# Self attention on eight cores: who copies the transposed rests of every second step

## Chip, cores and metric

The kernel runs as one program on the 8 cores of one Trainium2 chip. The metric is the device time in microseconds of the slowest core.

## What is computed

One block of a perceiver: cross attention of 256 latents to 4096 context rows, self attention over the latents, and a mixture of 16 experts (the best 4 of them) and a shared one. The change lies in self attention, with 16 heads of width 16 and 256 latents per batch:

```python
Q, K, V = circulant(x, wq), circulant(x, wk), circulant(x, wv)      # reshaped to 16 heads of width 16
attn_logits = jnp.einsum('bqhd,bkhd->bhqk', Q, K) * scale
attn_weights = jax.nn.softmax(attn_logits, axis=-1)
out_heads = jnp.einsum('bhqk,bkhd->bqhd', attn_weights, V)
out = circulant(out_merge, wo_c, wo_b)
```

Two cores share a batch. Each takes 128 of its 256 latents as queries and all 256 as keys.

## The kernel before

The program has three blocks one after the other: cross attention, self attention, the mixture. Within a block each engine has its own list of instructions, written in the order in which it runs them, and semaphores tie the lists together. All engines meet between the blocks.

The core of self attention is a loop over 8 steps of two heads (STEPS = 8). A step g passes through these stations:

- **scores(g)**, L1291, TensorE: six matmuls into one of three PSUM banks a_psS, 128 queries x 2 heads x 256 keys.
- **max(g)**, L1223, VectorE: one tensor_reduce over 128x512 gives the negated row maxima nmx.
- **exp(g)**, L1157, ScalarE: two activations (one per head) from a_psS into PM, with row sums.
- **rest(g)**, L1127, GpSimd: PM minus its upper 16 bits, into PL (float16).
- **turn(g)**, L1307 and L1308, TensorE: eight matmuls with an identity transpose the upper halves into a_psH and the rests into a_psL. Each of these has two banks, by g % 2.
- **H(g)**, L1230, VectorE: a_psH to PT_hi, 128x512, bf16. **L(g)**, L1166, ScalarE: a_psL to PT_lo, 128x512, float16. Both also wait until pv(g-2) has read the same buffer.
- **pv(g)**, L1318 and L1320, TensorE: sixteen matmuls with V into a_psO.

TensorE runs, in its iteration g: scores(g), turn(g-3), pv(g-5). In the first four iterations it fills in with keep_busy matmuls (L966). VectorE runs max(g), then H(g-3). ScalarE runs exp(g), then L(g-3). So turn(g) needs rest(g), H(g-2) and L(g-2), and pv(g) needs H(g) and L(g). The loop ends with iterations 8 to 10 without scores. In this tail ScalarE also runs two pieces of the experts' weight conversion (`experts.high`, L1420) and VectorE their counterparts (`experts.low`, L1425): ScalarE in the order L(5), high, L(6), high, L(7); VectorE H(5), H(6), low, H(7), low.

Behind the loop, VectorE takes the reciprocal of the row sums, copies a_psO (L1245), adds, scales and writes `merged`. TensorE transposes and projects it, VectorE adds it to x, and the mixture's block begins with the statistics of x (f_stats, L986).

Of the kernel before, what the change touches and what calls it, by code (L numbers as in the profile page):

```python
# [1019 lines left out]
def self_attention(nc, ins, xs, ident, weights, experts):  # L1020


    with ExitStack() as ctx:
# [3 lines left out]
        def sem(name):  # L1027
            return ctx.enter_context(nc.semaphore("sa_" + name))
# [58 lines left out]
        probs_turned = sem("probs_turned")  # L1087
        heads_copied = sem("heads_copied")
        rests_copied = sem("rests_copied")
        pv = sem("pv")  # L1090
        o_step = sem("o_step")
        o_ready = sem("o_ready")
# [37 lines left out]
        @block.scalar  # L1130
        def _(act):
            act.wait_ge(ln_step, 4)
            nc.scalar.activation(work[1][:, :], work[0][:, :], ACT.Sqrt).then_inc(root_ready, 1)

            nc.scalar.activation(a_spare[:, 0:1], ident[:, 0:1], ACT.Exp)
            experts.high(nc, act, 9, 3)
            for c in range(DC):
                act.wait_ge(turned, c + 1)
                nc.scalar.copy(YT[:, c, :], psH[:, c, 0:NLAT]).then_inc(turned_copied, 1)
            for i in range(2):  # L1140
                experts.high(nc, act, 10, i)
            act.wait_ge(weights.loaded, weights.LOADS)
            for u, (w, oc) in enumerate(QK_UNITS):
                act.wait_ge(qk_proj, u + 1)
                nc.scalar.activation(QK_OUT[w][0][:, oc, :], psS[:, 1 + u % 2, 0:QK_COLS[w]], ACT.Identity,
                                     bias=qk_bias[:, w, oc:oc + 1]).then_inc(qk_hi, 1)
            for r in range(IH):
                act.wait_ge(v_proj, r + 1)
                nc.scalar.copy(V[:, r, :, 0:ADH], psL[:, r, 0:D].rearrange("p (h d) -> p h d", h=AH)).then_inc(v_hi, 1)

            def exp_step(g):
                act.wait_ge(nmx_ready, g + 1)
                if g >= BUFS:
                    act.wait_ge(probs_turned, g - BUFS + 1)
                for i in range(2):
                    cols = slice(i * NLAT, (i + 1) * NLAT)
                    last = nc.scalar.activation(PM[:, g % BUFS, cols], psS[:, g % SBUFS, cols], ACT.Exp,  # L1157
                                                bias=nmx[:, g, i:i + 1],
                                                accum_out=den[:, 2 * g + i:2 * g + i + 1])
                last.then_inc(probs, 1)  # L1160

            def copy_step(g):
                act.wait_ge(probs_turned, g + 1)
                if g >= 2:
                    act.wait_ge(pv, g - 1)
                nc.scalar.copy(PT_lo[:, g % 2, :], psL[:, g % 2, :]).then_inc(rests_copied, 1)  # L1166

            for g in range(STEPS + TURN_LAG):
                if g < STEPS:
                    exp_step(g)  # L1170
                if g >= TURN_LAG:
                    copy_step(g - TURN_LAG)
                if STEPS <= g < STEPS + 2:
                    experts.high(nc, act, 10, 2 + g - STEPS)

            nc.scalar.activation(a_spare[:, 0:1], ident[:, 0:1], ACT.Sqrt)
            act.wait_ge(o_turned, 1)
            nc.scalar.copy(MT[:, :, :], psH[:, 0, 0:DC * OWN].rearrange("p (c n) -> p c n", c=DC)).then_inc(o_copied, 1)
            for i in range(2):
                experts.high(nc, act, 11, i)  # L1180

        @block.vector
        def _(dve):
            steps = [0]

            def link(ins):
                steps[0] += 1
                ins.then_inc(ln_step, 1)
                dve.wait_ge(ln_step, steps[0])

            normalize_rows(nc, dve, link, root_ready, xs, IH, stats, mean, work, rstd, Y, y_ready)

            dve.wait_ge(consts, 3)
            nc.vector.tensor_reduce(side_mask[:, :], head_mask[:, :].rearrange("p (r s) -> p s r", s=SIDES), AX.X,
                                    ALU.add).then_inc(side_ready, 1)
            dve.wait_ge(side_ready, 1)
            nc.vector.tensor_scalar(side_mask[:, :], side_mask[:, :], A_SCALE, None, ALU.mult).then_inc(side_ready, 1)
            dve.wait_ge(side_ready, 2)
            experts.low(nc, dve, 9, 3)
            for i in range(2):  # L1200
                experts.low(nc, dve, 10, i)
            dve.wait_ge(weights.loaded, weights.LOADS)
            for u, (w, oc) in enumerate(QK_UNITS):
                dve.wait_ge(qk_hi, u + 1)
                nc.vector.scalar_tensor_tensor(QK_OUT[w][1][:, oc, :], psS[:, 1 + u % 2, 0:QK_COLS[w]], qk_bias[:, w, oc:oc + 1],
                                               QK_OUT[w][0][:, oc, :], ALU.add, ALU.subtract).then_inc(qk_lo, 1)
                if w == 0:

                    dve.wait_ge(qk_lo, u + 1)
                    for part in range(2):  # L1210
                        for side in range(SIDES):
                            last = nc.vector.tensor_scalar(QM[part][:, oc, side, :], Q[part][:, oc, :],
                                                           side_mask[:, side:side + 1], None, ALU.mult)
                    last.then_inc(q_masked, 1)

            def value_step(r):
                dve.wait_ge(v_hi, r + 1)
                nc.vector.tensor_tensor(V[:, r, :, ADH:], psL[:, r, 0:D].rearrange("p (h d) -> p h d", h=AH),
                                        V[:, r, :, 0:ADH], ALU.subtract).then_inc(v_lo, 1)

            def head_step(g):
                dve.wait_ge(scores, g + 1)
                nc.vector.tensor_reduce(nmx[:, g, :], psS[:, g % SBUFS, :].rearrange("p (i n) -> p i n", i=2), AX.X,  # L1223
                                        ALU.max, negate=True).then_inc(nmx_ready, 1)

            def copy_step(g):
                dve.wait_ge(probs_turned, g + 1)
                if g >= 2:
                    dve.wait_ge(pv, g - 1)
                nc.vector.tensor_copy(PT_hi[:, g % 2, :], psH[:, g % 2, :]).then_inc(heads_copied, 1)  # L1230

            for g in range(STEPS + TURN_LAG):
                if g < STEPS:
                    head_step(g)
                if g < IH:
                    value_step(g)
                if g >= TURN_LAG:
                    copy_step(g - TURN_LAG)
                if g > STEPS:
                    experts.low(nc, dve, 10, 1 + g - STEPS)  # L1240

            dve.wait_ge(probs, STEPS)
            nc.vector.reciprocal(rden[:, :], den[:, :]).then_inc(o_step, 1)
            dve.wait_ge(pv, STEPS)
            nc.vector.tensor_copy(o_sum[:, :, :], acc[:, :, 0:ADH]).then_inc(o_step, 1)  # L1245
            dve.wait_ge(o_step, 2)
            nc.vector.tensor_tensor(o_sum[:, :, :], acc[:, :, ADH:], o_sum[:, :, :], ALU.add).then_inc(o_step, 1)
            dve.wait_ge(o_step, 3)
            nc.vector.tensor_tensor(o_sum[:, :, :], o_sum[:, :, :], rden[:, :].unsqueeze(2).broadcast_to([P, AH, ADH]),
                                    ALU.mult).then_inc(o_step, 1)  # L1250
            dve.wait_ge(o_step, 4)
            nc.vector.tensor_tensor(merged[:, :], o_sum[:, :, :].rearrange("p h d -> p (h d)"), v_bias[:, :],
                                    ALU.add).then_inc(o_ready, 1)
            for i in range(2):
                experts.low(nc, dve, 11, i)
            dve.wait_ge(xb_ready, 1)
            dve.wait_ge(o_proj, 1)
            nc.vector.tensor_tensor(xs[:, 0, :], psS[:, 1, 0:D], xb[:, :], ALU.add).then_inc(x_done, 1)

        @block.tensor  # L1260
        def _(pe):
# [18 lines left out]
            def score_step(g):  # L1280
# [11 lines left out]
                                                K[kk][rows, oc, :], start=(m == 0), stop=(m == len(TERMS) - 1))  # L1292
                last.then_inc(scores, 1)

            def turn_step(g):
                if g == 0:

# [2 lines left out]
                pe.wait_ge(rests, g + 1)  # L1300
                if g >= 2:
                    pe.wait_ge(heads_copied, g - 1)
                    pe.wait_ge(rests_copied, g - 1)
                heads = PM[:, g % BUFS, :].bitcast(BF16)
                for a in range(0, 2 * NLAT, P):
                    to = slice(a, a + P)
# [3 lines left out]

            def pv_step(g):
                pe.wait_ge(heads_copied, g + 1)
                pe.wait_ge(rests_copied, g + 1)
                for i in range(2):
                    h = 2 * g + i
                    for t in range(IH):
# [426 lines left out]
```

## Time and profile before

| | us |
|---|---|
| median of 3 runs | 593.8 |
| lowest and highest | 592.45, 594.4 |
| the profiled execution, its own time | 598.34 |
| its span on the slowest core, core 1 | 596.6 |
| spans of the eight cores | 589.2 to 596.6 |
| busy on core 1: TensorE, VectorE, ScalarE, GpSimd | 557.6, 476.1, 404.5, 183.8 |

Times of the trace are counted from the start of each core's span. The profiled execution's own time is 1.74 us above its span, which is what lies around the first and last instruction. A bracket at the end of a row gives the idle time of the engine before the row's first instruction and who released it.

### The profile page before, as it was taken

To read this page: it belongs to the slowest core of one execution; us is meant where nothing else is said; L and a number is where in the kernel's file an instruction comes from. 1 tells how busy PE (TensorE), PEld (TensorE's weight loads), DVE (VectorE), ACT (ScalarE), POOL (GpSimd) and SP (SyncE) were. 2 spreads that over 40 slices of the span, in tenths; PEclk is the share of its full clock that TensorE was granted. 3 is DMA by queue.
4 is the path that set the end of the run, shared out by engine and by line. 5 is a ranking of instruction groups with operands and counts; after the bars stand their busy time and mean duration, and the time that the engine had idled before them with its cause. 6 is when DMAs were issued, how large, how long until landed. Compare 5 with 4: busy or idle time off the path is not lost. (4 is left out here: it accounts for less than half of the span.)

```text
span 596.6 us, 16441 instructions; the slowest of 8 cores (589.2 to 596.6 us)
## 1 busy us (share of the span) xinstructions
PE 557.6 (93%) x6614; PEld 428.2 (72%) x6614; DVE 476.1 (80%) x715; ACT 404.5 (68%) x815; POOL 183.8 (31%) x237
## 2 busy tenths in 40 slices
PE   0579999999999999999999999999999999997897
PEld 0445688579867975797589768966896689655796
DVE  5998878878886987798779786988798869777775
ACT  6795676668566856785578567756775677566664
POOL 1104610561065006600650174027303720123123
PEclk9879999999999999999999999999999999999999
DMA  8925521552155115411650264035202655080000
GB/s 196 253 37 121 134 66 28 121 117 57 33 120 116 55 40 127 103 55 42 141 116 25 56 145 120 13 74 131 56 2 67 147 161 185 15 251 2 2 2 10
DMA packets 48491, 52.87 MB, mean 89 GB/s; under 512 B 7584, under 2 KB 35616, under 8 KB 47904
## 3 DMA queue, kind: packets, MB, share of 16 engines
q1 hardware_dynamic: 48416, 51.83, 34.9%
q8 instruction: 52, 0.85, 0.6%
q14 instruction: 23, 0.19, 0.1%
HBM read 23.36 MB, written 0.13 MB: 39 GB/s over the span
## 5 line engine op out<-in xcount | busy, mean ns | idle before, releaser
L680 DVE TENSOR_TENSOR PL<-PR 128x1024 f16<-128x1024 f32 x136 | 166.3, 1228 | 38.3 <-ACT PR L509 37.1
L667 DVE TENSOR_REDUCE maxes<-psS 128x2 f32<-128x1024 f32 x128 | 150.7, 1219 | 35.9 <-PE psS L832 35.9
L509 ACT ACTIVATE PR<-psS 128x1024 f32<-128x1024 f32 x136 | 139.7, 1027 | 42.4 <-PE psS L844 42.3
L388 POOL TENSOR_TENSOR K_lo<-Kf,K_hi 128x512 f16<-128x512 f32 x56 | 64.7, 1155 | 252.9 <-ACT Kf L475 230.6
L395 POOL TENSOR_TENSOR VP<-Vf,VP 128x256 f16<-128x256 f32 x136 | 92.2, 678 | 46.7 <-ACT VP L502 34.9
L747 PE MATMUL psV<-Wqkv_hi,W_mid 128*128 128x128 f16 x1088 | 99.6, 224 | 0.3
L747 PEld LDWEIGHTS psV<-Wqkv_hi,W_mid 128*128 128x128 f16 x1088 | 76.5, 100 | 18.0 <-issue 5.0
L855 PE MATMUL psK<-VP,PR 128*128 128x129 f16 x1088 | 84.8, 221 | 0.9 <-ACT PR L509 0.9
L844 PE MATMUL psS<-QA,KS 128*128 128x256 f16 x544 | 82.6, 275 | 0.7
L844 PE MATMUL psS<-QB,KU 65*128 65x256 f16 x544 | 80.8, 273 | 0.0
L855 PEld LDWEIGHTS psK<-VP,PR 128*128 128x128 bf16 x1088 | 71.5, 98 | 7.4 <-ACT PR L509 3.0
L747 PE MATMUL psV<-Wqkv_lo,W_mid 128*128 128x128 f16 x544 | 76.6, 224 | 0.0
L471 ACT ACTIVATE K_hi<-psK 128x512 f16<-128x512 f32 (+1 forms) x56 | 31.7, 567 | 55.2 <-PE psK L747 55.2
L501 ACT ACTIVATE Vf<-psV 128x256 f32<-128x256 f32 x136 | 53.2, 391 | 22.7 <-PE psV L747 21.3
L844 PEld LDWEIGHTS psS<-QB,KU 65*128 65x128 f16 x544 | 52.7, 97 | 6.7
L866 PE MATMUL psK<-VP,PL 128*128 128x65 f16 x1088 | 55.7, 194 | 0.6 <-DVE PL L680 0.6
L747 PE MATMUL psK<-W_mid,Wqkv_hi 128*128 128x512 f16 (+1 forms) x224 | 55.7, 372 | 0.0
L502 ACT ACTIVATE VP<-psV 128x256 f16<-128x256 f32 x136 | 54.3, 399 | 0.0
L844 PEld LDWEIGHTS psS<-QA,KS 128*128 128x128 f16 x544 | 44.2, 98 | 7.0 <-issue 1.8
L866 PEld LDWEIGHTS psK<-VP,PL 128*128 128x128 f16 x1088 | 46.3, 98 | 2.6 <-DVE PL L680 0.9
L832 PE MATMUL psS<-K_hi,Q_hi 64*128 64x512 f16 (+1 forms) x288 | 43.4, 380 | 0.5 <-DVE K_lo L649 0.5
L747 PEld LDWEIGHTS psV<-Wqkv_lo,W_mid 128*128 128x128 f16 x544 | 43.0, 100 | 0.0
(274 smaller groups left out, 730.8 us busy)
## 6 DMA issues: line engine op xcount, KB each, us to landing
KS<-K_hi SPq DMA_DIRECT2D x64, 128.0 KB, 2.3
KS<-K_lo SPq DMA_DIRECT2D x64, 128.0 KB, 2.4
KU<-K_hi SPq DMA_DIRECT2D x64, 128.0 KB, 2.4
W_early<-in_experts SPq DMA_DIRECT2D x6, 768.0 KB, 6.0
W_mid<-in_experts SPq DMA_DIRECT2D x6, 768.0 KB, 12.1
W_early<-in_ctx SPq DMA_DIRECT2D x4, 1024.0 KB, 10.5
W_late<-in_experts SPq DMA_DIRECT2D x5, 768.0 KB, 12.0
Wqkv_raw<-in_L_xattn_Wkv SPq DMA_DIRECT2D x16, 128.0 KB, 3.0
```

What stands on the lines that cost most here:

```text
L388: nc.gpsimd.tensor_tensor(K_lo[:, slot, cols], Kf[:, u % 2, 0:unit_width(u)], K_hi[:, slot, cols], ALU.subtract).then_inc(k_lo2, 1)
L395: nc.gpsimd.tensor_tensor(vflat[:, ds(s * 4, 4), XDH + 1:VW], Vf[:, s % 2, :].rearrange("p (t d) -> p t d", d=XDH), vflat[:, ds(s * 4, 4), ...
L501: nc.scalar.activation(Vf[:, s % 2, :], bank, ACT.Copy, scale=KV_DOWN)
L502: nc.scalar.activation(vflat[:, ds(s * 4, 4), 0:XDH], bank.rearrange("p (t d) -> p t d", d=XDH), ACT.Copy, scale=KV_DOWN).then_inc(v_hi, 1)
L509: nc.scalar.activation(PR[:, buf, :], psS[:, buf, :], ACT.Exp, scale=S_SCALE).then_inc(probs, 1)
L667: nc.vector.tensor_reduce(maxes[:, u, 2 * i:2 * i + 2], guesses[:, 2 * i:2 * i + 2, :], AX.X, ALU.max).then_inc(guess_read, 1)
L680: nc.vector.tensor_tensor(PL[:, buf, :], PR[:, buf, :], hi, ALU.subtract).then_inc(rest, 1)
L747: last = nc.tensor.matmul(out, w, m, start=(i == 0), stop=(i == len(pairs) - 1))
L832: last = nc.tensor.matmul(out, Q_hi[rows, i * P:(i + 1) * P], K_hi[rows, slot, cols], start=True, stop=True)
L844: last = nc.tensor.matmul(out, k, q, start=(part == 0 and t == 0), stop=(part == 1), skip_group_check=True)
L855: nc.tensor.matmul(acc[:, h, i, 0:VW], hi[:, 2 * a + 1:2 * (a + P):2], vflat[:, ds(s * 4 + t * 2 + h, 1), :], start=s < 1 and t == 0 and i ...
L866: last = nc.tensor.matmul(acc[:, h, i, 0:XDH + 1], PL[:, buf, a:a + P], vflat[:, ds(s * 4 + t * 2 + h, 1), 0:XDH + 1], start=False, stop=F ...
```

## The change

VectorE, not ScalarE, makes the copies L(1), L(3), L(5) and L(7), each directly behind H of the same step. They count on a semaphore of their own. ScalarE keeps its two waits at every step. TensorE's waits for L choose the semaphore by the step's parity.

```diff
+        rests_copied_dve = sem("rests_copied_dve")
@@ ScalarE, copy_step(g)
                 act.wait_ge(probs_turned, g + 1)
                 if g >= 2:
                     act.wait_ge(pv, g - 1)
-                nc.scalar.copy(PT_lo[:, g % 2, :], psL[:, g % 2, :]).then_inc(rests_copied, 1)
+                if g % 2 == 0:
+                    nc.scalar.copy(PT_lo[:, 0, :], psL[:, 0, :]).then_inc(rests_copied, 1)
@@ VectorE, copy_step(g)
                 nc.vector.tensor_copy(PT_hi[:, g % 2, :], psH[:, g % 2, :]).then_inc(heads_copied, 1)
+                if g % 2 == 1:
+                    nc.vector.tensor_copy(PT_lo[:, 1, :], psL[:, 1, :]).then_inc(rests_copied_dve, 1)
@@ TensorE
+            def wait_rests_copied(g):
+
+                pe.wait_ge(rests_copied_dve if g % 2 else rests_copied, g // 2 + 1)
+
@@ turn_step(g)
                     pe.wait_ge(heads_copied, g - 1)
-                    pe.wait_ge(rests_copied, g - 1)
+                    wait_rests_copied(g - 2)
@@ pv_step(g)
                 pe.wait_ge(heads_copied, g + 1)
-                pe.wait_ge(rests_copied, g + 1)
+                wait_rests_copied(g)
```

## Rows read from the trace of the kernel before

**Rows 1.** The page, its head and its first part: busy time by engine, core 1.

```profile
span 596.6 us, 16441 instructions; the slowest of 8 cores (589.2 to 596.6 us)
PE 557.6 (93%) x6614; PEld 428.2 (72%) x6614; DVE 476.1 (80%) x715; ACT 404.5 (68%) x815; POOL 183.8 (31%) x237
```

**Rows 2.** A stretch of core 1: us; busy (count) PE, PEld, DVE, ACT, POOL; clock; DMA.

```profile
528.00:546.00 18.00, 16.21 (x193) 11.37 (x191) 13.50 (x24) 14.83 (x45) 8.32 (x8) 1.00 0.37 111
```

**Rows 3.** The chain that ended last, in order of time: start, us, what.

```profile
550.35 0.44 DVE f_stats L986
...
593.97 0.48 DVE x_out L1597
```

**Rows 4.** TensorE's timeline on core 1: start, us, instruction.

```profile
539.90 0.23 PE L1307 MATMUL a_psH<-ident_b,PM 128*128 128x128 bf16 x1
...
540.88 0.22 PE L1307 MATMUL a_psH<-ident_b,PM 128*128 128x128 bf16 x1 [0.17 <-ACT PT_lo L1166]
...
542.38 0.22 PE L1307 MATMUL a_psH<-ident_b,PM 128*128 128x128 bf16 x1 [0.71 <-ACT PT_lo L1166]
...
543.02 0.22 PE L1307 MATMUL a_psH<-ident_b,PM 128*128 128x128 bf16 x1
...
544.02 0.19 PE L1318 MATMUL a_psO<-V,PT_hi 128*128 128x32 f16 x1 [0.21 <-DVE PT_hi L1230]
...
545.09 0.19 PE L1318 MATMUL a_psO<-V,PT_hi 128*128 128x32 f16 x1 [0.70 <-DVE PT_hi L1230]
```

**Rows 5.** VectorE's timeline on core 1.

```profile
536.26 0.69 DVE L1230 CAST PT_hi<-a_psH 128x512 bf16<-128x512 f32 x1 [0.29 <-PE a_psL L1308]
537.02 0.69 DVE L1223 TENSOR_REDUCE nmx<-a_psS 128x2 f32<-128x512 f32 x1
...
539.32 0.69 DVE L1230 CAST PT_hi<-a_psH 128x512 bf16<-128x512 f32 x1
540.01 0.69 DVE L1223 TENSOR_REDUCE nmx<-a_psS 128x2 f32<-128x512 f32 x1
...
543.27 0.69 DVE L1230 CAST PT_hi<-a_psH 128x512 bf16<-128x512 f32 x1 [0.81 <-PE a_psO L1320]
543.88 0.55 DVE L1425 SCALAR_TENSOR_TENSOR W_mid<-W_mid 128x384 f16<-128x384 f32 x1
544.35 0.68 DVE L1230 CAST PT_hi<-a_psH 128x512 bf16<-128x512 f32 x1
544.95 0.55 DVE L1425 SCALAR_TENSOR_TENSOR W_mid<-W_mid 128x384 f16<-128x384 f32 x1
...
545.58 0.36 DVE L1245 COPY a_o_sum<-a_psO 128x256 f32<-128x256 f32 x1
```

**Rows 6.** ScalarE's timeline on core 1.

```profile
537.74 0.47 ACT L1157 ACTIVATE PM<-a_psS,nmx 128x256 f32<-128x256 f32 x1 [0.24 <-DVE nmx L1223]
...
538.66 0.58 ACT L1166 CAST PT_lo<-a_psL 128x512 f16<-128x512 f32 x1
539.24 0.47 ACT L1157 ACTIVATE PM<-a_psS,nmx 128x256 f32<-128x256 f32 x1
...
540.73 0.48 ACT L1157 ACTIVATE PM<-a_psS,nmx 128x256 f32<-128x256 f32 x1
...
541.65 1.07 ACT L1166 CAST PT_lo<-a_psL 128x512 f16<-128x512 f32 x2
...
544.20 0.59 ACT L1166 CAST PT_lo<-a_psL 128x512 f16<-128x512 f32 x1
544.80 1.28 ACT L1176 ACT_TABLE_LOAD   x1
```

**Rows 7.** GpSimd's timeline on core 1: rest(7), the last of eight.

```profile
541.83 1.04 POOL L1127 TENSOR_TENSOR a_PL<-PM 128x512 f16<-128x512 f32 x1 [0.46 <-ACT PM L1157]
```

**Rows 8.** One microsecond on core 4, columns as in rows 2, granted clock third from last.

```profile
541.00:542.00 1.00, 1.00 (x3) 0.38 (x2) 0.50 (x2) 0.00 (x0) 0.00 (x0) 0.50 0.00 0
```

**Rows 9.** VectorE's timeline on core 4: from the loop's end to the mixture.

```profile
539.80 0.36 DVE L1245 COPY a_o_sum<-a_psO 128x256 f32<-128x256 f32 x1
...
545.16 0.43 DVE L986 BATCH_NORM_STATS2 f_stats<-xs 128x6 f32<-128x256 f32 x1 [0.32 <-PEq L1023]
```

## The prediction

> **What bounds the kernel now.** I start with the page. The slowest core's span is 596.6 us, and TensorE is busy for 93% of it [rows 1]. That is an average over three blocks and says nothing of self attention, so I go to the stretch in which its loop runs. There, in 18.00 us, TensorE is busy 16.21 (filling matmuls included), ScalarE 14.83, VectorE 13.50 and GpSimd 8.32 [rows 2]. No engine leads by much, so the order of the instructions decides. The chain that ended last reaches back only to the mixture's first instruction at 550.35, because all engines meet there [rows 3]. Whatever the loop takes longer is handed on whole: nothing in that chain waits for something that started earlier, and its last row starts at 593.97.
>
> The timelines show what the loop waits for, in two stretches. In the steady part everything ties. From turn(4) at 539.90 to turn(5) at 540.88 [rows 4] only 0.17 us is a wait, for L(3). ScalarE takes 1.49 to 1.50 us from exp(5) to exp(6) and to exp(7): 0.92 for the exps and 0.58 for the copy (537.74, 538.66, 539.24, 540.73) [rows 6]. But max(7) runs from 540.01 to 540.70 [rows 5], so exp(7) was also just released by VectorE. In the tail TensorE waits. Turn(6) at 542.38 waited 0.71 us for L(4), which ScalarE could begin only behind exp(7), at 541.65 [rows 4, 6]. Pv(6) waited 0.21 and pv(7) 0.70 for H(6) and H(7) [rows 4].
>
> **The change, worked out.** It takes four copies of 0.58 us off ScalarE [rows 6] and puts four on VectorE. The trace of before has no VectorE copy of a_psL to float16. The nearest row is the same shape from PSUM with a 16-bit output, H, at 0.69 us [rows 5]. I bound it by 0.58 (ScalarE's own time for this copy) and 1.04 (GpSimd's for the same number of elements [rows 7]), and take 0.69. What matters for the queue is the step from one start to the next where the second is not waiting: H(6) at 543.27 to the next instruction at 543.88 is 0.61, H(7) to its successor 0.60 [rows 5]. I take 0.61. That is +0.61 us of VectorE for each pair H, L.
>
> Now I replay the loop with these steps. H(1) at 536.26 is unchanged. L(1) starts at 536.87 and max(5) at 537.48, where it started at 537.02: +0.46. Exp(5) moves from 537.74 to 538.21, L(2) on ScalarE to 539.12, and exp(6) to 539.70, from 539.24. VectorE meanwhile: H(2) 538.09, max(6) 538.70, H(3) 539.32 (as before; it waits for pv(1)), L(3) 539.93, max(7) 540.54 instead of 540.01. It ends at 541.23, exp(7) starts at 541.27 instead of 540.73, and L(4) behind it at 542.18 instead of 541.65: **+0.53**. ScalarE stands idle for 0.66 us ahead of exp(7), from 540.61: the time it was relieved of turns into a wait for VectorE.
>
> For TensorE, turn(4) needs L(2), ready at 539.70 + 0.12 = 539.82 (0.12 is what lies between L(4)'s end, 541.65 + 0.58, and turn(6) to within some hundredths). It stays at 539.90, with 0.08 to spare. Turn(5) needs L(3), which ends at 540.62, so its wait of 0.17 shrinks to almost nothing. That gain is lost at once, since turn(6) needs L(4): 542.91 instead of 542.38. GpSimd's rest(7) follows exp(7), moves from 541.83 to 542.36 and ends at 543.40, ahead of turn(7) at 543.55. H(5), L(5) (542.37 to 543.06) and H(4) fit into gaps.
>
> In the tail H(6) waits for pv(4) and goes from 543.27 to 543.80, H(7) from 544.35 to 544.88 behind the weight piece. Before, L(7) ran on ScalarE at 544.20, beside H(7). Now it stands behind H(7) on VectorE: 545.49 to 546.18. Pv(7) needs both, and goes from 545.09 to 546.24. That is **another +0.61, or 0.62 with rounding**. Queued behind L(7) on VectorE are the last weight piece, the reciprocal and the copy of a_psO. They end together with pv(7), so the copy goes from 545.58 to 546.73.
>
> The sum is 0.53 + 0.62 = **+1.15 us**. The edits at nothing: the relief of ScalarE in the tail (its table load at 544.80 ends at 546.08, and TensorE's transposed output is not there until after `merged`; if that cover were gone it would cost at most the 1.28), the parity waits (same count of waits), and the two waits ScalarE keeps at odd steps (turn(3) and pv(1) are past before exp(7)). No DMA is moved. With the bounds: at 0.58 per copy the step is 0.11 shorter behind each of L(1), L(3) and L(7), so +0.82; at 1.04 the step is about 0.96, L(1) and L(3) each push the next maximum by 0.35 more, and L(7) pv(7) by 0.35, so about +2.2.
>
> One rule weighs here. The row shows that VectorE starts the next instruction 0.61 us after one that lasts 0.69 [rows 5]. The Trainium skill, "VectorE: DVE Perf Modes", section "The DRAIN you can't avoid", says that the next operation does not start until the pipe is empty, and adds that one that is not held starts earlier. By the first half alone the sum would be 1.95; by the second it is the 1.15 above. The trace is with the second.
>
> **Rivals.**
> *The full step.* L on VectorE is followed only after its whole 0.69. Replayed so: max(5) 537.64, exp(5) 538.37, exp(6) 539.86, max(7) 541.09, exp(7) 541.82 (+1.09), pv(7) about +1.95. The time is 595.75. Against it are the 0.60 and 0.61 of two rows. Chance 0.07.
> *Only the tail counts.* If the delay of the maxima is absorbed (a max(5) that VectorE starts with less distance, an L(4) that gets done sooner), L(7) alone costs 0.6: 594.4. Against it: turn(6) had no reserve, it waited 0.71 for L(4). Chance 0.15.
> *The clock falls.* TensorE's gaps in the tail grow from 0.71 to about 1.2 us. On core 4 the granted clock is 0.50 (1.2 GHz) behind this tail [rows 8], and from the copy of a_psO to the mixture that core takes 5.36 us [rows 9] where core 1 takes 4.77 at the full 2.4 GHz [rows 3, 5]: 0.59 more. If it now happens on the slowest core, the sum is 1.74: 595.55. What TensorE did before was a run of short bursts with gaps below a microsecond. The Trainium skill, "TensorE: Matmul & The Clock Gate", section "A second HAM failure mode: psum-queue depth-cycling", describes a clock that swings when the engine idles briefly between groups of matmuls; core 4's fall fits that. Chance 0.22.
> *The other side: ScalarE sets the pace.* If VectorE's extra copies hid in its idle time, TensorE would shed the waits for ScalarE, 0.17 + 0.71 = 0.88 us, and the time would be 592.9. It decides at max(7): this holds if it still starts at 540.01. For that L(3) would have to fit between H(3) at 539.32 and 540.01, where the difference of 0.69 is just H itself [rows 5]. Chance 0.04.
>
> **How the numbers follow.** My forecast, +1.15, has a chance of 0.52. The sum is made against the profiled execution's own 598.34, which becomes 599.5; this stands 4.5 above the median of the runs, 593.8. A part of a microsecond in a fixed order moves both alike, so the median becomes 594.95, or 595.0. This is +0.2%. A measurement of this kernel tells about 0.3% (1.8 us) from no change; the three runs alone spread over 1.95. So the forecast reads as no change. Slower by over 0.3% takes a shift of over 1.8: the full step with the clock, the upper bound of the copy's cost, or the forecast plus the spread of the runs, in all 0.22. Faster by over 0.3% has no mechanism (the best case gives 0.9 us) and only the spread: 0.03. Range, for 8 times in 10: from the best case at 592.9 to the dear copy's +2.2 and half of the spread above it, 1.0: 592.9 to 597.0. Were it not for the rivals, the forecast's own range would be 594.2 to 595.9.
>
> **What the changed profile would show.** L1166 on ScalarE four times and four VectorE casts into PT_lo at about 0.69, with 0.61 from start to start. Max(5) starts 1.2 us behind H(1), not 0.76. ScalarE waits some 0.7 us for nmx ahead of exp(7). TensorE's wait ahead of turn(6) grows from 0.71 to about 1.2, and pv(7) waits about 1.3, with the VectorE copy into PT_lo as its releaser. From H(1) to the copy of a_psO it is 10.47 us instead of 9.32. Wrong it would be if max(5) came no later, if pv(7) followed H(7) directly, if the clock fell inside the loop, or if the mixture's part, which is the same code, differed by more than the loop does.

## The result, and the profile after

The changed kernel takes 596.26 us (median of 22 runs) where the kernel before takes 593.81 (22 runs). The ratio is 1.0043, with a 95% interval from 1.0033 to 1.0053, which is 2.5 us. It is slower, by more than the 0.3% that the prediction called no change; it had expected its own +1.15 us to read as no change and gave a slowdown of over 0.3% a chance of 0.22. The forecast was 595.0. The measured time lies in the stated range of 592.9 to 597.0, the direction of the sum was right, and its size was less than half of what was measured. (Ratios leave out runs in which one die was disturbed.)

The mixture's part was not alike in the two profiled executions. In the one of before, TensorE ran at a granted clock of about 0.88 for 12 us of it; in the one of after, at 1.00. From the mixture's first instruction to the end of the span it is 46.2 to 47.4 us on the cores of the one, and 45.0 to 45.2 us on all cores of the other eleven profiles, before_filled below among them. So the spans of these two executions (596.6 and 595.0 us on the slowest core) say nothing of the change. All twelve profiles of this study are therefore compared on the stretch from H(1) to the mixture's first instruction.

First the order of the instructions. This is VectorE's timeline on core 4 of the changed kernel, a core on which the clock held until some 1.5 us before the copy of a_psO, and whose loop is as long as where it held throughout. H is L1232 here, L on VectorE L1234, the maximum L1225:

```profile
530.72 0.69 DVE L1232 CAST PT_hi<-a_psH 128x512 bf16<-128x512 f32 x1 [0.29 <-PE a_psL L1316]
531.33 0.68 DVE L1234 CAST PT_lo<-a_psL 128x512 f16<-128x512 f32 x1
531.93 0.68 DVE L1225 TENSOR_REDUCE nmx<-a_psS 128x2 f32<-128x512 f32 x1
...
533.78 0.69 DVE L1232 CAST PT_hi<-a_psH 128x512 bf16<-128x512 f32 x1
534.39 0.68 DVE L1234 CAST PT_lo<-a_psL 128x512 f16<-128x512 f32 x1
534.99 0.68 DVE L1225 TENSOR_REDUCE nmx<-a_psS 128x2 f32<-128x512 f32 x1
...
538.38 0.69 DVE L1232 CAST PT_hi<-a_psH 128x512 bf16<-128x512 f32 x1 [0.92 <-PE a_psO L1328]
...
539.45 0.69 DVE L1232 CAST PT_hi<-a_psH 128x512 bf16<-128x512 f32 x1
540.05 0.68 DVE L1234 CAST PT_lo<-a_psL 128x512 f16<-128x512 f32 x1
...
541.28 0.42 DVE L1249 COPY a_o_sum<-a_psO 128x256 f32<-128x256 f32 x1
...
547.81 0.43 DVE L986 BATCH_NORM_STATS2 f_stats<-xs 128x6 f32<-128x256 f32 x1 [0.32 <-PEq L1023]
```

Max(5) starts 1.21 us behind H(1), where it was 0.76 [rows 5]. Max(7) starts 1.21 us behind H(3), where it was 0.69. The copy of a_psO starts 10.56 us behind H(1), where it was 9.32. The VectorE copies last 0.68 us and the next instruction starts 0.60 behind. Then the mixture: it starts 6.53 us behind the copy of a_psO, where it was 4.77 on core 1 [rows 3, 5] and 5.36 on core 4 [rows 9]. The change moves no instruction in this stretch.

ScalarE's timeline on the same core, exp(5), exp(6), exp(7) and L(4):

```profile
532.69 0.47 ACT L1158 ACTIVATE PM<-a_psS,nmx 128x256 f32<-128x256 f32 x1 [1.21 <-PE a_psL L1316]
...
534.07 0.49 ACT L1158 ACTIVATE PM<-a_psS,nmx 128x256 f32<-128x256 f32 x1
...
535.84 0.47 ACT L1158 ACTIVATE PM<-a_psS,nmx 128x256 f32<-128x256 f32 x1 [0.73 <-PE a_psL L1316]
...
536.75 0.58 ACT L1168 CAST PT_lo<-a_psL 128x512 f16<-128x512 f32 x1
```

ScalarE is now idle for 0.73 us ahead of exp(7). The releaser that the row names, TensorE's transposes, had long been done: max(7) ends at 534.99 + 0.68 = 535.67. But from there to exp(7) it is 0.17 us. Before, it was 0.03 (540.01 + 0.69 to 540.73) [rows 5, 6]. This 0.14 was not in the sum.

TensorE's waits on core 4, turn(6) and pv(7), with pv(6) between:

```profile
537.48 0.22 PE L1315 MATMUL a_psH<-ident_b,PM 128*128 128x128 bf16 x1 [1.47 <-ACT PT_lo L1168]
...
539.12 0.19 PE L1326 MATMUL a_psO<-V,PT_hi 128*128 128x32 f16 x1 [0.21 <-DVE PT_hi L1232]
540.88 0.18 PE L1326 MATMUL a_psO<-V,PT_hi 128*128 128x32 f16 x1 [1.39 <-DVE PT_lo L1234]
541.09 2.72 PE L966 MATMUL a_psS<-W_first 128*128 128x512 f16 x6
543.61 0.63 PE L1350 MATMUL a_psH<-ident,merged 128*128 128x128 f32 x2
```

Against 0.71 and 0.70 before [rows 4] the two waits are twice as long. The releaser of pv(7) is L(7) on VectorE, as forecast. The last two rows are the filling behind the loop, six matmuls, and the transposes of `merged` behind it. VectorE has written `merged` at 543.07; TensorE gets to it 0.54 us later, because the six matmuls take 2.72 us. In the kernel before, on core 1, they took 1.46, and TensorE then waited 0.61 us for `merged`:

```profile
545.30 1.46 PE L966 MATMUL a_psS<-W_first 128*128 128x512 f16 x6
547.37 0.44 PE L1342 MATMUL a_psH<-ident,merged 128*128 128x128 f32 x2 [0.61 <-DVE merged L1252]
```

Now the granted clock (columns as in rows 2, clock third from last), core 4 and then core 2, the slowest core of this profile:

```profile
540.00:541.00 1.00, 0.12 (x5) 0.15 (x6) 1.00 (x3) 0.88 (x2) 0.00 (x0) 0.50 0.02 8
541.00:542.00 1.00, 1.00 (x11) 0.45 (x10) 0.96 (x4) 0.00 (x0) 0.00 (x0) 0.50 0.00 0
542.00:543.00 1.00, 1.00 (x4) 0.35 (x3) 0.93 (x3) 0.00 (x0) 0.00 (x0) 0.50 0.00 0
543.00:544.00 1.00, 1.00 (x4) 0.59 (x3) 0.08 (x1) 0.00 (x0) 0.00 (x0) 0.50 0.00 0
```

```profile
538.00:539.00 1.00, 0.00 (x0) 0.00 (x0) 1.00 (x2) 1.00 (x6) 0.35 (x1) 0.76 0.08 16
539.00:540.00 1.00, 0.81 (x8) 0.84 (x9) 0.17 (x1) 0.47 (x2) 0.69 (x1) 0.50 0.00 0
...
544.00:545.00 1.00, 1.00 (x4) 0.41 (x3) 0.93 (x3) 0.00 (x0) 0.00 (x0) 0.50 0.00 0
```

On core 2 the clock falls to 1.2 GHz in the gap ahead of turn(6), inside the loop, within a microsecond that has no matmul at all. Read like this over all eight cores, the clock is at 0.50 for a stretch on **every** core of the changed kernel, on two in the profile of before. In the table, "loop" is from H(1) to the copy of a_psO, "behind" from there to the mixture, lowest and highest of the eight cores; "sum" is the mean over the cores of both. The ratio from it is worked out from that sum alone, against before's 14.24 us and 593.8 us. The last column is a second measurement, of all the runs that the ratio uses: how much longer a core's span is than before's in microseconds, as a mean over the eight cores, with an interval of about 95%. For the changed kernel itself the record lacks before's spans by core.

| kernel | loop | behind | cores whose clock fell | sum | ratio from it | measured ratio | mean span, all runs |
|---|---|---|---|---|---|---|---|
| before | 9.31 to 9.32 | 4.77 to 5.44 | 2 | 14.24 | 1 | 1 | 0 |
| changed | 10.55 to 10.98 | 5.26 to 6.73 | 8 | 16.81 | 1.0043 | 1.0043 | not on record |
| after_filled | 10.55 to 10.56 | 4.81 to 4.82 | 0 | 15.37 | 1.0019 | 1.0012 | +1.10 ± 0.30 |
| no_idle_waits | 10.42 to 10.43 | 4.82 | 0 | 15.24 | 1.0017 | 1.0012 | +0.94 ± 0.16 |
| double_copies | 10.42 to 10.84 | 4.77 to 6.58 | 6 | 16.03 | 1.0030 | 1.0032 | +1.68 ± 0.20 |
| three_moved | 9.95 to 10.38 | 4.77 to 6.13 | 6 | 15.49 | 1.0021 | 1.0031 | +1.29 ± 0.30 |
| last_moved | 9.91 | 4.82 to 5.42 | 2 | 14.86 | 1.0010 | 1.0010 | +0.80 ± 0.20 |
| relief_only | 9.45 to 9.46 | 4.77 to 5.44 | 3 | 14.44 | 1.0003 | 1.0012 | +0.67 ± 0.22 |
| before_filled | 9.31 to 9.32 | 4.77 to 4.78 | 0 | 14.09 | 0.9997 | 0.9995 | -0.24 ± 0.24 |
| pieces_late | 9.05 | 5.06 to 5.07 | 0 | 14.12 | 0.9998 | 0.9999 | -0.06 ± 0.22 |
| one_piece_late | 9.04 to 9.05 | 4.83 to 4.85 | 0 | 13.89 | 0.9994 | 0.9989 | -0.49 ± 0.19 |
| pieces_early | 9.04 to 9.05 | 4.84 | 0 | 13.89 | 0.9994 | 0.9991 | -0.40 ± 0.21 |

The sums, less 14.24, lie within the last column's intervals, save for relief_only: its sum says 0.20, the runs 0.67. What makes that difference was not found. The ratio worked out for the changed kernel meets the measured one to the fourth digit; as the one is a mean over the cores of one execution and the other goes by the slowest core, so close an agreement is luck.

Whether the falls are an accident of the single profiles can be read from all runs too, by the mean granted clock of a core over its whole span. It is 0.988 in the changed kernel, 0.989 in double_copies, 0.991 in three_moved and last_moved, 0.992 in before and relief_only, and 0.993 in after_filled and before_filled: nearly the order of the table's fourth column.

### The profile page after: what moved, and what is told of

It reads as the page before. It is cut to its first block and busy times, and to the rows that moved or that the text cites. A ratio compares the mean times of both kernels' runs of the same rounds, so it can differ in the third digit from the quotient of the medians.

```text
span 595.0 us, 16441 instructions; the slowest of 8 cores (590.2 to 595.0 us)
## 1 busy us (share of the span) xinstructions
PE 552.4 (93%) x6614; PEld 426.1 (72%) x6614; DVE 478.2 (80%) x719; ACT 402.3 (68%) x811; POOL 184.0 (31%) x237
## 5 line engine op out<-in xcount | busy, mean ns | idle before, releaser
L747 PE MATMUL psV<-Wqkv_hi,W_mid 128*128 128x128 f16 x1088 | 96.3, 219 | 0.7
L747 PEld LDWEIGHTS psV<-Wqkv_hi,W_mid 128*128 128x128 f16 x1088 | 74.3, 98 | 16.9 <-ACT VP L502 2.1
L747 PE MATMUL psV<-Wqkv_lo,W_mid 128*128 128x128 f16 x544 | 74.8, 219 | 0.0
L866 PEld LDWEIGHTS psK<-VP,PL 128*128 128x128 f16 x1088 | 46.2, 98 | 2.6 <-DVE PL L680 0.9
L747 PEld LDWEIGHTS psV<-Wqkv_lo,W_mid 128*128 128x128 f16 x544 | 41.8, 98 | 0.0
```

Source lines behind the costliest of these rows:

```text
L747: last = nc.tensor.matmul(out, w, m, start=(i == 0), stop=(i == len(pairs) - 1))
L866: last = nc.tensor.matmul(acc[:, h, i, 0:XDH + 1], PL[:, buf, a:a + P], vflat[:, ds(s * 4 + t * 2 + h, 1), 0:XDH + 1], start=False, stop=F ...
```

## The experiments

Theory A: the order costs 1.24 us, and the rest of the 2.5 us is TensorE's clock, which falls because its gaps in the tail have grown. Theory B: the fallen clock is hidden, and the order or something elsewhere costs it all.

### after_filled: the change, with TensorE's tail filled

```diff
+TAIL_FILL = (5, 0, 1, 5, 0)
@@ TensorE's loop, behind pv_step
+                if g >= STEPS:
+                    keep_busy(nc, psS[:, 2, :], experts.first, TAIL_FILL[g - STEPS])
```

> The changed kernel with TensorE filled in the loop's tail: 5 keep_busy matmuls behind pv(3), 1 behind pv(5), 5 behind pv(6), where it otherwise waits. Theory A (the order costs 1.24 us and the fallen clock the rest): the granted clock stays 1.00 on all cores behind the loop, from H(1) to the copy of a_psO 10.5 us, from there to the mixture 4.8 us, ratio to before 1.002. Theory B (the clock is hidden, the rest is noise or lies elsewhere): ratio 1.004 as in the change. A filler that overshoots its gap would add up to 0.5 us.

Measured: ratio 1.0012 (1.0000 to 1.0024). Behind the loop the granted clock is 1.00 on all eight cores, and the stretch is 4.81 to 4.82 us instead of 5.26 to 6.73. The loop stays at 10.55 to 10.56. Core 4, the same kind of stretch as above:

```profile
538.00:539.00 1.00, 0.75 (x4) 0.13 (x2) 1.00 (x3) 0.99 (x2) 0.00 (x0) 1.00 0.03 8
...
540.00:541.00 1.00, 0.70 (x4) 0.10 (x1) 0.93 (x3) 0.00 (x0) 0.00 (x0) 1.00 0.00 0
```

Eleven matmuls whose results nobody reads take 1.44 us off the mean of the cores (16.81 - 15.37). Its interval and the change's do not overlap. Theory B is out, since the filling changes the clock and the stretch behind the loop and leaves the order and the loop as they were; the clock's share is shown.

### before_filled: the kernel before, filled

The same edit in the kernel before, with `TAIL_FILL = (3, 0, 1, 3, 0)`.

> The kernel before with the tail filled: 3, 0, 1, 3, 0 keep_busy matmuls. Theory A: the clock no longer falls on the two cores in eight on which it did, loop part 9.3 us on all, behind it 4.8 us; ratio 0.999 to 1.000, since the slowest core is seldom one of them. Theory B: ratio 1.000.

Measured: 0.9995 (0.9984 to 1.0005); the clock falls on no core, loop 9.31 to 9.32, behind it 4.77 to 4.78. As theory A has it, but the ratio can't be told from 1.

### double_copies: VectorE burdened, ScalarE not relieved

```diff
+        PT_extra = sb("PT_extra", [P, 4, 2 * NLAT], F16)
@@ VectorE, copy_step(g)
+                if g % 2 == 1:
+                    nc.vector.tensor_copy(PT_extra[:, g // 2, :], psH[:, 1, :])
                 nc.vector.tensor_copy(PT_hi[:, g % 2, :], psH[:, g % 2, :]).then_inc(heads_copied, 1)
```

> The kernel before, in which VectorE makes H(1), H(3), H(5), H(7) twice, once into a spare tile, ahead of the real one; ScalarE keeps all eight L. VectorE's queue is as long as with the change, ScalarE is not relieved. If the delay comes from VectorE's queue alone: from H(1) (the first of the pair) to the copy of a_psO 10.5 us where the clock holds, exp(7) 5.0 to 5.1 us behind H(1), the clock falls on most cores, ratio 1.003 to 1.005. If the relief of ScalarE gives something back in the change, this one is slower than the change, from 10.6 to 11 us.

Measured: 1.0032 (1.0020 to 1.0044), loop 10.42 to 10.43 on the seven cores on which the clock held up to turn(6), exp(7) 4.98 us behind the first of the pair. So VectorE's longer queue costs 1.11 us (10.42 less 9.31) with ScalarE doing all its work. The replay had 1.15. The loop is 0.13 shorter than with the change, which no_idle_waits below explains.

### relief_only: ScalarE relieved, VectorE not burdened

The changed kernel without VectorE's L at odd steps, and without TensorE's waits for them; the rests of the odd steps count as zero. For that GpSimd clears the buffer once (0.52 us at 510.84 on core 0), ahead of the loop; behind its next instruction GpSimd is idle for 10.77 us, here as in the changed kernel.

```diff
+            nc.gpsimd.memset(PT_lo[:, 1, :], 0.0).then_inc(consts, 1)
@@ VectorE, copy_step(g)
-                if g % 2 == 1:
-                    nc.vector.tensor_copy(PT_lo[:, 1, :], psL[:, 1, :]).then_inc(rests_copied_dve, 1)
@@ wait_rests_copied(g)
-                pe.wait_ge(rests_copied_dve if g % 2 else rests_copied, g // 2 + 1)
+                if g % 2 == 0:
+                    pe.wait_ge(rests_copied, g // 2 + 1)
```

> The changed kernel without VectorE's four copies: L(1), L(3), L(5), L(7) are made by nobody, and the rests of the odd steps count as zero (part of the computation left out). What the relief of ScalarE is worth by itself. By the replay nothing: max(7) still starts at scores(7), L(4) still stands behind exp(7), 9.3 us from H(1) to the copy of a_psO, exp(7) at 4.47, ratio 1.000. Rival (ScalarE sets the pace): TensorE loses its waits for ScalarE, 8.4 us, ratio 0.9985.

Measured: 1.0012 (1.0003 to 1.0021), so the relief gains nothing. Loop 9.45 to 9.46, exp(7) at 4.61, each 0.14 more than before, where no change had been expected. TensorE's wait ahead of turn(6) is 1.15 us and the clock falls on three cores. The rival in which ScalarE sets the pace is out. ScalarE's timeline on core 0, exp(7), and ahead of it VectorE's max(7):

```profile
532.13 0.47 ACT L1159 ACTIVATE PM<-a_psS,nmx 128x256 f32<-128x256 f32 x1 [0.61 <-PE a_psO L1328]
```

```profile
531.27 0.69 DVE L1226 TENSOR_REDUCE nmx<-a_psS 128x2 f32<-128x512 f32 x1
```

From the end of max(7), 531.96, to exp(7) it is 0.17 us, as in the change, with no VectorE copy in the kernel at all. What is left to cause it, of what the change alters, are the two waits ahead of exp(7) that guard no copy any more.

### no_idle_waits: the change, filled, without those waits

The filling is that of after_filled. The edit beside it:

```diff
-                act.wait_ge(probs_turned, g + 1)
-                if g >= 2:
-                    act.wait_ge(pv, g - 1)
                 if g % 2 == 0:
+                    act.wait_ge(probs_turned, g + 1)
+                    if g >= 2:
+                        act.wait_ge(pv, g - 1)
                     nc.scalar.copy(PT_lo[:, 0, :], psL[:, 0, :]).then_inc(rests_copied, 1)
```

> The changed kernel, filled as in the first run of this study, without the two waits that ScalarE keeps at odd steps. In the change exp(5) starts 0.05 and exp(7) 0.11 us later behind its maximum than in the replay. If these waits cost that: exp(7) 5.02 us behind H(1) instead of 5.12, the loop 10.46 instead of 10.56. If not, both stay. Ratio 1.001 to 1.002 either way.

Measured: exp(7) 4.98 to 4.99 us behind H(1) instead of 5.11 to 5.12, loop 10.42 to 10.43 instead of 10.55 to 10.56. Ratio 1.0012 (1.0003 to 1.0022), which can't be told from after_filled. ScalarE on core 4, exp(7), and VectorE's max(7), which ends at 536.10:

```profile
536.14 0.47 ACT L1159 ACTIVATE PM<-a_psS,nmx 128x256 f32<-128x256 f32 x1 [0.64 <-DVE nmx L1226]
```

```profile
535.42 0.68 DVE L1226 TENSOR_REDUCE nmx<-a_psS 128x2 f32<-128x512 f32 x1
```

The gap is 0.04 us again. So the two kept waits cost 0.13 to 0.14 us, by this run and by relief_only; 0.10 had been expected here. And 10.42 is just what double_copies has: relieving ScalarE of four copies, together with the choice of TensorE's semaphore by parity, which double_copies lacks, is worth nothing in the loop.

### three_moved and last_moved: the two places apart

Both give the copies to VectorE by a list, `(1, 3, 5)` and `(7,)` instead of all four:

```diff
+        BY_DVE = (1, 3, 5)
@@ ScalarE, copy_step(g)
-                if g % 2 == 0:
-                    nc.scalar.copy(PT_lo[:, 0, :], psL[:, 0, :]).then_inc(rests_copied, 1)
+                if g not in BY_DVE:
+                    nc.scalar.copy(PT_lo[:, g % 2, :], psL[:, g % 2, :]).then_inc(rests_copied, 1)
@@ VectorE, copy_step(g)
+                if g in BY_DVE:
+                    nc.vector.tensor_copy(PT_lo[:, g % 2, :], psL[:, g % 2, :]).then_inc(rests_copied_dve, 1)
@@ wait_rests_copied(g)
+                mine = [x for x in range(g + 1) if (x in BY_DVE) == (g in BY_DVE)]
+                pe.wait_ge(rests_copied_dve if g in BY_DVE else rests_copied, len(mine))
```

> L(1), L(3), L(5) on VectorE, L(7) back on ScalarE. By the replay pv(7) loses the 0.61 us and keeps 0.53: from H(1) to the copy of a_psO 9.9 us where the clock holds. Theory A: TensorE's last wait is shorter again, the clock falls on fewer cores than with the change, ratio 1.001 to 1.003. Rival (the delay of the maxima is absorbed, only the tail counts): 9.3 us and ratio 1.000.

> Only L(7) on VectorE. By the replay the maxima stay where they were and pv(7) comes 0.61 us later: 9.9 us from H(1) to the copy of a_psO where the clock holds. Theory A: the clock falls on more than two cores, ratio 1.001 to 1.003. Rival (only the tail counts): all of the change's cost, so 10.5 us and 1.004.

Measured: three_moved 1.0031 (1.0017 to 1.0045), loop 9.95 to 9.96 on the six cores on which the clock held up to turn(6), and a fall of the clock, there or later, on six cores. Last_moved 1.0010 (0.9997 to 1.0023), loop 9.91, a fall on two. Against 9.31 the two places cost 0.64 and 0.60. They add up to the change's 1.24. With the 0.14 of the kept waits taken off, 0.50 of the 0.64 is left for VectorE's queue. "Only the tail counts" is out: three of the four copies, all ahead of the tail, cost the larger half. Last_moved also hints at which gap matters for the clock: it lengthens the wait ahead of pv(7) and leaves that ahead of turn(6), and the clock falls on two cores, as before. Three_moved lengthens the wait ahead of turn(6), and it falls on six. But relief_only lengthens that wait too, to 1.15 us, and the clock falls on three; and for last_moved a fall on more than two cores had been expected, which did not come. With one profile each this is a hint, not more.

### Is there a version that beats both?

What holds H(7) in the kernel before is the weight piece ahead of it on VectorE. Three versions, all with the tail filled (3, 0, 1, 1, 0), move it.

```diff
@@ pieces_late: both low pieces behind `merged`
-                if g > STEPS:
-                    experts.low(nc, dve, 10, 1 + g - STEPS)
...
+            for i in range(2):
+                experts.low(nc, dve, 10, 2 + i)
@@ one_piece_late: the first behind H(7), the second behind `merged`
-                if g > STEPS:
-                    experts.low(nc, dve, 10, 1 + g - STEPS)
+                if g == STEPS + 2:
+                    experts.low(nc, dve, 10, 2)
...
+            experts.low(nc, dve, 10, 3)
@@ pieces_early (told in words): high pieces ahead of V's copies, low pieces on both sides of value_step(0)
```

> The kernel before with the tail filled (3, 0, 1, 1, 0) and VectorE's two weight pieces of the tail moved behind the output of self attention. H(7) no longer stands behind a piece of 0.47 us. By the replay H(7) starts 0.42 us earlier, 8.9 us from H(1) to the copy of a_psO, the stretch behind it 4.8 to 5.0 us, ratio 0.9985 to 0.9995. If the pieces' new place delays the addition to x, the gain is lost there and the ratio is 1.000.

> The kernel before with the tail filled and VectorE's first piece of the tail behind H(7), its second behind the output of self attention. By the rows of the run with both pieces late (9.05 and 5.07 us): 9.05 again, and 4.8 behind it since only one piece of 0.47 us is in the way, ratio 0.999 to 0.9998.

> The kernel before with the tail filled (3, 0, 1, 1, 0) and the two weight pieces of the tail moved, on ScalarE and on VectorE, to the start of the loop, where both engines wait for TensorE (gaps of 1.3 us and of 0.6 and 0.8 us). H(7) no longer stands behind a piece. By the replay from H(1) to the copy of a_psO 8.9 us (9.05 as with the pieces late, if the reciprocal's place costs the same), behind it 4.8, ratio 0.9985 to 0.9995. If the pieces do not fit into the gaps, the first maximum or the copies of V come later and H(1) with them, and the gain is gone.

Measured: pieces_late 0.9999 (0.9990 to 1.0009). The loop shrinks to 9.05, but the pieces are in the way behind it (5.07 instead of 4.78), and the gain is gone. One_piece_late: 0.9989 (0.9980 to 0.9999), loop 9.05 and 4.84 behind. Pieces_early: 0.9991 (0.9982 to 1.0001) with the same two numbers. Its pieces fit into the gaps at the start (core 1):

```profile
523.08 0.68 DVE L1224 TENSOR_REDUCE nmx<-a_psS 128x2 f32<-128x512 f32 x1
523.68 0.55 DVE L1430 SCALAR_TENSOR_TENSOR W_mid<-W_mid 128x384 f16<-128x384 f32 x1
...
524.73 0.55 DVE L1430 SCALAR_TENSOR_TENSOR W_mid<-W_mid 128x384 f16<-128x384 f32 x1
...
525.61 0.69 DVE L1224 TENSOR_REDUCE nmx<-a_psS 128x2 f32<-128x512 f32 x1 [0.33 <-PE a_psS L1294]
```

By the traces both are 0.35 us below the kernel before (14.24 to 13.89), by the runs 0.5 to 0.7 us. Of the 0.35 the filling alone gives 0.15 (before_filled, 14.09) and the pieces' new place 0.20. Both beat the changed kernel clearly. That they beat the kernel before, the intervals only just say for the one and just fail to say for the other; by the mean over the cores (-0.49 ± 0.19 and -0.40 ± 0.21 us) both do.

The loop came to 9.05, not to the 8.9 of the replay, and the traces show why. This is core 0 of pieces_late: H(6) and H(7), then L(7), then pv(7).

```profile
535.78 1.34 DVE L1231 CAST PT_hi<-a_psH 128x512 bf16<-128x512 f32 x2 [0.80 <-PE a_psO L1321]
536.71 0.58 ACT L1167 CAST PT_lo<-a_psL 128x512 f16<-128x512 f32 x1
537.44 0.18 PE L1319 MATMUL a_psO<-V,PT_hi 128*128 128x32 f16 x1 [0.32 <-ACT PT_lo L1167]
```

H(7) ends at 537.12 (535.78 + 1.34), L(7) on ScalarE at 537.29, and pv(7) now waits for L(7), on all eight cores of all three versions. So pv(7) comes 0.16 us earlier than before and not 0.42 (8.67 behind H(1), which is at 528.77, against 8.83 [rows 4, 5]). The copy of a_psO gains 0.11 more, as VectorE has no piece ahead of it any longer.

## Why the prediction missed the size

**The replay of VectorE's queue: right.** +1.15 was predicted; double_copies shows 1.11, and no_idle_waits the same. L on VectorE took 0.68 us against the 0.69 assumed, the step 0.60 against 0.61. Max(5) came 1.21 us behind H(1), as forecast, and max(7) 4.27 where the replay had 4.28. (The 0.12 us taken from the end of L(4) to turn(6) is 0.15 by the rows that it goes by, 542.23 to 542.38 [rows 4, 6]; no step hangs on it.) The full step as a rival is out, and with it the first half of the Trainium skill's rule, "VectorE: DVE Perf Modes", section "The DRAIN you can't avoid", for instructions that are not held: the trace agrees with its second half. The bounds of 0.58 and 1.04 for the copy were much wider than needed.

**ScalarE's relief and the parity waits at nothing: right.** The loop of double_copies, without the relief and the parity waits, and that of no_idle_waits, with both, are equal (10.42), and relief_only's is longer than before's by no more than the kept waits cost. ScalarE was idle by 0.73 us ahead of exp(7), where 0.66 had been worked out.

**"The two waits ScalarE keeps at odd steps" at nothing: wrong, by 0.14 us.** The step argued that their conditions are long met. They are. But they stand in ScalarE's queue between exp(6) and exp(7), and the start behind max(7) took 0.17 us instead of 0.03. Taking them out gives it back. How the engine spends that time was not tried.

**The clock: the step that failed.** The forecast put the fall at nothing, and as a rival gave it a chance of 0.22 and a price of 0.59 us on the slowest core, read off core 4 of the kernel before. It fell on eight cores of eight. After_filled puts its price, as a mean over the cores, at 1.44 us: more than all of the order's cost. What core 4 of before could not show is how long the clock would stay down. There it was at 0.50 for 3.4 us, which cost 0.59. In the changed kernel it was at 0.50 for 3.4 us on one core, for 6.8 on six and for 10.2 on one. Against the 15.37 of after_filled that cost 0.7 us on the first, 0.9 to 1.9 on the six and 2.2 on the last. On three cores, 0, 2 and 7, it fell ahead of turn(6), and 0.42 us of the price lies inside the loop (10.98 against 10.56). Why it stayed down longer is not shown; nor is what picks the cores where it falls, as the waits are alike on all eight. The error of method was to take the chance and the price from a tail with waits of 0.7 us, while the same sum said that both would grow to 1.2 or more. The sum with the clock's fall stood among the rivals at +1.74 and would have been the nearer forecast, though still short of the 2.5. The page "TensorE: Matmul & The Clock Gate" of the Trainium skill, section "A second HAM failure mode: psum-queue depth-cycling", names brief idling between groups of matmuls as a cause of a swinging clock. The traces agree: the longest gap in the loop was 1.5 us.

**The signs of being wrong.** The prediction had named four. Two came true: the clock fell inside the loop, on three cores as early as ahead of turn(6), and the mixture's part differed by more than the loop between the two profiled executions. The second is no effect of the change: the eleven other profiles agree in that part, and only the profiled execution of before stands apart.

**The range: held, in part by luck.** Its upper end came from a copy of 1.04 us, which took 0.68, and from the spread of the runs. The time of 596.26 came to lie in it by a fall of the clock that the upper end had not been worked out from.

**The sum as measured:** 1.11 for VectorE's queue, 0.13 for the kept waits, 1.29 for the clock (1.44, less the 0.15 that its fall already cost before, by before_filled) make 2.53 us. The stretches give 2.57 (16.81 - 14.24); the rest of 0.04 lies behind the loop, where after_filled has 4.82 and before_filled 4.77, and was not followed up.

## What to carry to other kernels

When a replay says that a gap of TensorE grows, price the gap's clock as well as its length. See on how many cores the clock already falls there; if it does on some, count with more of them and with a longer stretch at the low clock, and ask what then lies on the path at half the speed. A delay that is worked out to the hundredth can be less than half of what it sets off. Filling such gaps with idle matmuls took back 1.44 us of 2.57 here without touching the order. When a copy goes to another engine, take out the waits that guarded it too: though long met, they cost 0.13 us here.

## What the runs showed of the hardware

- With gaps of at most 0.71 us in the tail TensorE lost its clock on two cores of eight, with two of 1.3 to 1.5 us on all eight, and with one such gap on six (three_moved) or two (last_moved). It fell to 0.50 (1.2 GHz) for 3.4 to 10.2 us. Filled gaps left it at 1.00 in this stretch on every core of six kernels.
- The filling that stands behind the loop is itself on the path once the clock is down: its six matmuls took 2.72 us at 0.50 on core 4, where VectorE had `merged` ready after 1.98. At the full clock they took 1.46.
- Two satisfied semaphore waits in ScalarE's queue cost 0.13 to 0.14 us at the next instruction that was released by another engine (exp(7), 0.17 us behind max(7) instead of 0.03 to 0.04).
